# Eleven dummy matmuls in place of eight, and head 0's maxima and shift row ahead of the output weights and head 2's queries

## The chip, the cores and the metric

The program runs on all 8 cores of one Trainium2 chip. Every core works on its own 256 of the 2048 tokens and no core waits for another. The time of a run is that of the slowest core, in microseconds (us). Cores 0 to 3 are one die, cores 4 to 7 the other.

## The reference

One transformer layer over `x` of 2048 tokens by 128, in float32, with 8 heads and low-rank (32-wide) queries and keys:

```
c_q, c_kv = x @ W_DQ + b_DQ, x @ W_DKV + b_DKV
q = concat(c_q @ W_UQ + b_UQ, c_q @ W_QR + b_QR)          per head
k = concat(c_kv @ W_UK + b_UK, x @ W_KR + b_KR)
o = softmax(q k^T / sqrt(160)) @ (c_kv @ W_UV + b_UV)
x = layernorm(x + o @ W_O + b_O)
x = layernorm(x + (silu(x wg^T) * (x wu^T)) wd^T)         wg, wu, wd from integers
```

## The kernel before

The key side is folded into the queries, so that all heads share one set of keys of 64 features (32 latent, 32 rotary) over the 2048 tokens. For head h a query matrix `q` (256 tokens) is made by one matmul (`queries`, L583); its high part goes to `q_hh` (ScalarE, L332) and its low part to `q_hl` (VectorE, L431).

For every head two things are then done. First the maxima: 8 **pieces** (`piece`, L623), each 128 tokens by 512 keys, go into the two banks of `mscore` in turn, and VectorE reduces each (`maximum`, L412); a piece may overwrite a bank only when its maximum is done. From the 8 maxima VectorE forms the head's **shift** (L417, L424), TensorE turns it into a row (`rows`, L630), and ScalarE copies the row into `q_hm` (L369). Second the **scores** (L655, L656): 4 steps of 8 matmuls a head (steps are numbered g = 0 to 31), which need the row; the exponential (ScalarE, L384); and the contraction with the values (`contract`, L668), two steps together.

Pieces run a head ahead of the scores: 0 to 7 are head 0's, 8 to 15 head 1's. The order in every engine's queue is written out by hand, and each queue is worked off in that order, waiting on semaphores. The stretch ahead of the loop is what the diff touches:

- TensorE: dummy matmuls (`warm`, L568), the product of the query weights (L682), the query latent `cq` (L687, needs the first chunk of `xT`), keys 0 (`keys`, L576), queries 0, then keys 1 to 3, pieces 0 to 7, the query biases (`query_biases`, L604), queries 1 and 2 and the values (`values`, L590: 16 small transposes into bank 2), all interleaved. Then the first half of the output weights (`output_weights`, L597: 4 heads of `uv2` by `wo`, into `ctx_ps`), two pieces, the row of head 0, scores 0, two pieces, scores 1 and the second half of the output weights. This last waits on `wvo_ok` 1, for both halves use `ctx_ps`:

```
            pe.wait_ge(wvo_ok, 1)
            output_weights(1, range(HEADS // 2))
```

- ScalarE: high keys (`keys_hi`, L324), float keys (`keys_f`, L327), the identity (L354), queries 1 and 2, the values (L359), the row of head 0 (L369), the first half of the output weights (L363), and in the loop the exponentials, with the second half behind that of g = 1.
- VectorE: the maxima and, behind maximum 2, the query biases `u` (L490).
- GpSimd: low keys (`keys_lo`, L263), then the high parts of queries 1 and 2 (L270, L275).

`values(c)` waits for at least three chunks of `k_f`, since the transposes write into bank 2, from which the third chunk is read. In the loop, contractions 0 and 1 follow at g = 1, behind pieces 12 and 13, scores 2 and pieces 14 to 17.

Of the kernel before, what the change touches and what calls it, by code (L numbers as in the profile page):

```python
# [16 lines left out]
def attention_ffn(nc, x, xT, latw, qw, wqr, vw, bo, ffw, out):  # L17
# [8 lines left out]
    T, D = x.shape  # L26
    S = xT.shape[0] * xT.shape[2]
    HEADS, R = wqr.shape[1], wqr.shape[2]
# [8 lines left out]
    KT = S // P  # L37
    CH = 512
    NC = S // CH
# [12 lines left out]
    NP = 4  # L52


    WARM_START, WARM_NORM = 8, 8
    assert D == P and TT == 2 and NC == 4


# [8 lines left out]
    Q_EARLY = 3  # L67
# [10 lines left out]
    with ctx:  # L78
# [34 lines left out]
        ident = sb("ident", [P, P])  # L113
        ident_r = sb("ident_r", [P, P], F32R)
# [8 lines left out]
        vals = sb("vals", [P, KT, FEAT])  # L123
# [36 lines left out]
        misc = ps("misc", [P, CH])  # L160
# [4 lines left out]
        const, filled = sem("const"), sem("filled")  # L165
# [36 lines left out]
        def bank(n):  # L202

            return (score[0], score[1], mscore)[n // 2][:, (n % 2) * CH:(n % 2 + 1) * CH]

        def query_ps(hd):

            return misc[:, T:2 * T] if hd == 2 else misc[:, 0:T]

        def queries_due(hd):  # L210

            return max(hd + 1, Q_EARLY) if hd else 1

        def row_ps(hd):

# [100 lines left out]
        @block.scalar  # L316
        def _(act):
            act.dma_start(qw_sb[:, :], qw).then_inc(in_qw, 16)
            act.dma_start(wqr_sb[:, :, :], wqr).then_inc(in_qr, 16)

            def keys_hi(c):

                act.wait_ge(k_ps, c + 1)
                nc.scalar.activation(k_hi2[:, chunk(c)], bank(c), ACT.Identity, bias=bk_sb).then_inc(khi_ok, 1)  # L324

            def keys_f(c):
                nc.scalar.activation(k_f[:, chunk(c)], bank(c)[0:FEAT, :], ACT.Identity, bias=bk_sb[0:FEAT]).then_inc(kf_ok, 1)  # L327

            def queries(hd):

                act.wait_ge(q_ps, queries_due(hd))
                nc.scalar.copy(q_hh[:, head_cols(hd)], query_ps(hd)).then_inc(qhh_ok, 1)  # L332


            act.wait_ge(wq_ps, 1)
            wq_out = misc[0:RB, 0:HEADS * RB].rearrange("p (h c) -> p h c", h=HEADS)
            for r in range(2):
                nc.scalar.copy(wq[:, :, r, 0:R], wq_out[:, :, 0:R]).then_inc(wq_ok, 1)
            nc.scalar.copy(uw[:, :], wq_out[:, :, R]).then_inc(wq_ok, 1)

            act.wait_ge(cq_ps, 1)
            nc.scalar.activation(cq[:, :], ctx_ps[0:RB, 0:T], ACT.Identity, bias=bdq_sb[0:RB]).then_inc(cq_ok, 1)
            keys_hi(0)
            queries(0)
            keys_hi(1)
            keys_hi(2)
            keys_f(0)
            keys_hi(3)
            keys_f(1)
            keys_f(2)  # L350
            keys_f(3)

            act.wait_ge(const, CONST_ALL)
            nc.scalar.mul(ident_r[:, :], ident[:, :], 0.5).then_inc(ident_ok, 1)  # L354
            queries(1)
            queries(2)

            act.wait_ge(val_ps, KT)
            nc.scalar.copy(vals[:, :, 0:R], bank(2).rearrange("p (t c) -> p t c", t=KT)).then_inc(vals_ok, 1)  # L359

            def output_weights(n):
                act.wait_ge(wvo_ps, n + 1)
                nc.scalar.copy(wvo[:, n * HEADS // 2:(n + 1) * HEADS // 2, 0:D],  # L363
                               ctx_ps[0:CR, :].rearrange("p (h d) -> p h d", h=HEADS // 2)).then_inc(wvo_ok, 1)

            def shift_row(hd):

                act.wait_ge(row_ok, hd + 1)
                nc.scalar.copy(q_hm[FEAT:FEAT + 1, head_cols(hd)], row_ps(hd)).then_inc(row_in, 1)  # L369

            def context(hd):

                act.wait_ge(pv_ok, (hd + 1) * STEPS)
                nc.scalar.copy(ctx_sb[:, hd, :], ctx_ps[0:CR, 0:T]).then_inc(ctx_ok, 1)  # L374

            shift_row(0)
            output_weights(0)
            for g, (hd, s) in enumerate(STEP):

                act.wait_ge(score_ok, g + 1)  # L380
                if g >= NP:

                    act.wait_ge(pv_ok, g - NP + 1)
                nc.scalar.activation(p_f[g % NP][:, :], score[g % 2][:, :], ACT.Exp, scale=SCALE).then_inc(pf_ok, 1)  # L384
                if s == 0 and hd:
                    context(hd - 1)
                if g == 1:
                    output_weights(1)
                if s == ROW_STEP and hd + 1 < HEADS:
                    shift_row(hd + 1)  # L390
                if queries_in(g) is not None:
                    queries(queries_in(g))

            nc.scalar.activation(junk[:, :], mhalf[:, 0:1], ACT.Silu)  # L394
            context(HEADS - 1)

            for t in range(TT):

                act.wait_ge(x1T_ps, t + 1)
                nc.scalar.copy(x1T_hi[:, t * P:(t + 1) * P], (ctx_ps, misc)[t][:, 0:P]).then_inc(x1T_ok, 1)  # L400
            for k in range(HT):
                act.wait_ge(gate_ok, k + 1)
                nc.scalar.activation(sil[:, k, :], bank(2 * k)[:, 0:T], ACT.Silu).then_inc(sil_ok, 1)

        @block.vector
        def _(dve):
# [78 lines left out]
            queries_lo(0)  # L485
            for n in range(HP):
                maximum(n)
                if n == 2:
                    dve.wait_ge(u_ps, 1)
                    nc.vector.tensor_scalar(u[:, :, :], ctx_ps[:, T:T + TILES].rearrange("p (t h) -> p h t", h=HEADS),  # L490
                                            2.0, None, ALU.mult).then_inc(u_ok, 1)
# [73 lines left out]
        def _(pe):  # L565
# [8 lines left out]
            def keys(c):  # L574
                pe.wait_ge(in_x[c], 16)
                nc.tensor.matmul(bank(c), wk_sb, xT_sb[:, chunk(c)], start=True, stop=True).then_inc(k_ps, 1)  # L576

            def queries(hd):
                if hd < Q_EARLY:
                    weights, latent = wq[:, hd], cq[:, :]  # L580
                else:
                    weights, latent = wq_parts[:, hd - Q_EARLY], cq_parts[:, :]
                nc.tensor.matmul(query_ps(hd), weights.rearrange("p a b -> p (a b)"), latent,  # L583
                                 start=True, stop=True).then_inc(q_ps, 1)

            def values(c):

                pe.wait_ge(kf_ok, max(c + 1, 3))
                for t in range(c * KT // NC, (c + 1) * KT // NC):
                    nc.tensor.transpose(bank(2)[:, t * R:(t + 1) * R], k_f[0:R, t * P:(t + 1) * P],  # L590
                                        ident[0:R, 0:R]).then_inc(val_ps, 1)

            def output_weights(n, heads):

                for h in heads:
                    hd = n * HEADS // 2 + h
                    last = nc.tensor.matmul(ctx_ps[0:CR, h * D:(h + 1) * D], uv2_sb[:, hd, :], wo_sb[:, hd, :],  # L597
                                            start=True, stop=True)
                if h == HEADS // 2 - 1:
                    last.then_inc(wvo_ps, 1)  # L600
# [7 lines left out]
            def piece(n):  # L608

                hd, k = divmod(n, HP)
                c, t = divmod(k, TT)
                tile = hd * TT + t

                pe.wait_ge(qhh_ok, hd + 1)
                if n > 1:

                    pe.wait_ge(piece_max, n - 1)
                if hd == 0:  # L620

                    pe.wait_ge(khi_ok, c + 1)
                nc.tensor.matmul(bank(4 + n % 2), q_hh[:, tile * P:(tile + 1) * P], k_hi2[:, chunk(c)],  # L623
                                 start=True, stop=True).then_inc(piece_ok, 1)
# [67 lines left out]
            pe.wait_ge(wqr_ok, WQR_ALL)  # L692
            queries(0)
            keys(1)
            keys(2)


            piece(0)
            piece(1)
            keys(3)  # L700
            piece(2)
            query_biases()
            piece(3)

            pe.wait_ge(qlo_ok, 1)
            queries(1)
            piece(4)
            queries(2)
            pe.wait_ge(const, CONST_ALL)
            piece(5)  # L710
            for c in range(3):
                values(c)
            piece(6)
            values(3)
            piece(7)

            pe.wait_ge(u_ok, 1)
            pe.wait_ge(in_vw, 16)
            output_weights(0, range(HEADS // 2))
            for n in pieces_at[0][:PRE[0]]:  # L720
                piece(n)
            pe.wait_ge(ident_ok, 1)
            rows(0)

            pe.wait_ge(filled, 5)
            scores(0)
# [2 lines left out]

            pe.wait_ge(vals_ok, 1)  # L730
            scores(1)

            pe.wait_ge(wvo_ok, 1)
            output_weights(1, range(HEADS // 2))
# [119 lines left out]
```

## Time and profile before

| | us |
|---|---|
| median of two runs (123.27 and 123.78) | 123.53 |
| the profiled execution, whole | 122.81 |
| its slowest core (core 2), first to last instruction | 120.9 |
| its fastest core (core 3) | 117.7 |

The profiled execution has 1.9 us around the span of its slowest core. The profile names the engines PE (TensorE matmul), PEld (its weight loads), DVE (VectorE), ACT (ScalarE), POOL (GpSimd) and SP (the queue that issues most DMAs). PE is busy for 111.1 of the 120.9 us on core 2, DVE for 64.7, ACT for 53.3 and POOL for 16.5.

### The profile page before, as it was taken

How to read it: one execution, taken by the hardware profiler on the slowest of the kernel's cores; microseconds unless marked ns; L12 is line 12 of the kernel's file. 1: busy time of each engine (PE TensorE's matmuls, PEld its weight loads, DVE VectorE, ACT ScalarE, POOL GpSimd, SP SyncE). 2: the span in 40 equal slices, each digit the busy share in tenths (PEclk: the TensorE clock that was granted, in tenths of full speed). 3: DMA queues.
4: the chain of work that ended last, by engine and by line, in shares of the span. 5: the costliest groups of instructions: out<-in, count | busy, mean ns of one | idle time of the engine just before them, and what ended most of it. 6: DMA issues, size and time to landing. Idle time of an engine off the chain costs nothing.

```text
span 120.9 us, 1975 instructions; the slowest of 8 cores (117.7 to 120.9 us)
## 1 busy us (share of the span) xinstructions
PE 111.1 (92%) x744; PEld 79.7 (66%) x745; DVE 64.7 (54%) x163; ACT 53.3 (44%) x80; POOL 16.5 (14%) x33
## 2 busy tenths in 40 slices
PE   6899998998999999999999999999999999976840
PEld 2334576994777685877778586777859768742830
DVE  5105647349484936677397666739455202026451
ACT  3067921444173445437344543735434476360500
POOL 4235997000010001001000100100000000002010
PEclk9999955579999999999999999999999999999999
DMA  0999501000000000000000000000000000000001
GB/s 23 289 287 284 206 0 28 5 0 0 0 0 0 3 5 0 0 0 5 0 3 0 0 0 5 0 0 0 0 5 0 0 0 0 5 0 0 0 0 43
DMA packets 2092, 3.62 MB, mean 30 GB/s; under 512 B 257, under 2 KB 1123, under 8 KB 2084
## 3 DMA queue, kind: packets, MB, share of 16 engines
q1 hardware_dynamic: 1896, 3.21, 9.0%
q10 hardware_dynamic: 188, 0.30, 0.7%
q8 instruction: 6, 0.10, 0.3%
q14 instruction: 2, 0.02, 0.0%
HBM read 3.14 MB, written 0.13 MB: 27 GB/s over the span
## 4 chain that ended last, share of the span: by engine, by line
PE 81%; issue 7%; DMA 4%; ACT 2%; DVE 2%; POOLq 1%; POOL 1%; SPq 0%; DVEq 0%
PE ctx_ps L668 23%; PE mscore L623 16%; PE score L655 15%; PE score L656 13%; DMA xT_sb<-in_xT 4%; PE score L576 3%; PE misc L676 2%; PE ctx_ps L597 2%; PE misc L583 2%; PE score L590 1%; PE misc L630 1%; ACT L394 1%; ACT p_f L384 1%; POOLq L78 1%; PE score L676 1%
## 5 line engine op out<-in xcount | busy, mean ns | idle before, releaser
L412 DVE TENSOR_REDUCE mx_part<-mscore 128x1 f32<-128x512 f32 x64 | 41.5, 686 | 29.8 <-PE mscore L623 29.5
L384 ACT ACTIVATE p_f<-score 128x1024 f32<-128x1024 f32 x32 | 32.7, 1025 | 21.2 <-PE score L656 21.2
L655 PE MATMUL score<-q_hl,k_hi 128*128 128x256 f32 x128 | 34.9, 304 | 0.5 <-issue 0.5
L656 PE MATMUL score<-q_hm,k_lo 65*128 65x256 f32 x128 | 33.1, 291 | 0.0
L668 PE MATMUL ctx_ps<-p_f,vals 128*64 128x256 f32 x256 | 31.2, 385 | 0.0
L655 PEld LDWEIGHTS score<-q_hl,k_hi 128*128 128x128 f32 x128 | 25.4, 199 | 4.3 <-issue 3.8
L656 PEld LDWEIGHTS score<-q_hm,k_lo 65*128 65x128 f32 x128 | 25.5, 200 | 0.5
L623 PE MATMUL mscore<-k_hi,q_hh 128*128 128x512 f32 x64 | 25.2, 450 | 0.6 <-DVE mx_part L412 0.3
L668 PEld LDWEIGHTS ctx_ps<-p_f,vals 128*64 128x64 f32 x256 | 16.9, 136 | 10.9 <-issue 3.4
L623 PEld LDWEIGHTS mscore<-k_hi,q_hh 128*128 128x128 f32 x64 | 11.5, 202 | 5.0 <-issue 4.9
L270 POOL CAST q_hl<-q_hh 64x256 fp32r<-64x256 f32 x8 | 3.2, 402 | 56.4 <-ACT q_hh L332 56.4
L369 ACT CAST q_hm<-misc 1x256 fp32r<-1x256 f32 x7 | 2.5, 360 | 12.2 <-PE misc L630 12.2
L443 DVE RECIPROCAL rden<-misc 128x1 f32<-128x1 f32 x14 | 1.6, 155 | 10.3 <-PE misc L676 10.3
L374 ACT COPY ctx_sb<-ctx_ps 97x256 f32<-97x256 f32 x8 | 3.0, 370 | 8.6 <-PE ctx_ps L668 8.6
L314 POOL TENSOR_TENSOR rstd<-veps,mhalf 128x2 f32<-128x2 f32 x2 | 1.4, 700 | 38.4 <-DVE veps L470 38.4
L431 DVE TENSOR_TENSOR q_hl<-misc,q_hh 64x256 fp32r<-64x256 f32 x8 | 3.4, 427 | 5.6 <-ACT q_hh L332 5.4
L568 PE MATMUL mscore<-busy_w 128*128 128x512 bf16 x15 | 5.3, 513 | 1.1 <-DVE wvo L478 1.1
L263 POOL TENSOR_TENSOR k_lo<-k_f,k_hi 64x512 fp32r<-64x512 f32 x4 | 5.0, 1264 | 1.5 <-ACT k_f L327 1.4
L676 PEld LDWEIGHTS misc<-wvo,ctx_sb 97*128 97x128 f32 x28 | 4.1, 190 | 0.4
L676 PE MATMUL misc<-wvo,ctx_sb 97*128 97x129 f32 x28 | 4.3, 274 | 0.0
L455 DVE SCALAR_TENSOR_TENSOR resid<-misc,rden,resid 128x128 f32<-128x128 f32 x14 | 4.2, 343 | 0.0
L332 ACT CAST q_hh<-misc 128x256 fp32r<-128x256 f32 x8 | 2.9, 373 | 2.8 <-PE misc L583 2.8
(98 smaller groups left out, 81.3 us busy)
## 6 DMA issues: line engine op xcount, KB each, us to landing
xT_sb<-in_xT SPq DMA_DIRECT2D x4, 256.0 KB, 5.8
vw_sb<-in_vw SPq DMA_DIRECT2D x1, 900.0 KB, 9.0
wint<-in_ffw SPq DMA_DIRECT2D x1, 576.0 KB, 10.5
qw_sb<-in_qw ACTq DMA_DIRECT2D x1, 264.0 KB, 4.3
resid<-in_x SPq DMA_DIRECT2D x1, 128.0 KB, 9.4
out<-resid SPq DMA_DIRECT2D x2, 64.0 KB, 1.6
wq_parts<-wq_lo SPq DMA_DIRECT2D x1, 82.5 KB
latw_sb<-in_latw SPq DMA_DIRECT2D x1, 81.5 KB, 4.2
```

Source lines behind the costliest of these rows:

```text
L263: nc.gpsimd.tensor_tensor(k_lo1[0:FEAT, chunk(c)], k_f[:, chunk(c)], k_hi2[0:FEAT, chunk(c)], ALU.subtract).then_inc(klo_ok, 1)
L384: nc.scalar.activation(p_f[g % NP][:, :], score[g % 2][:, :], ACT.Exp, scale=SCALE).then_inc(pf_ok, 1)
L412: nc.vector.reduce_max(mx_part[:, hd * TT + t, c:c + 1], bank(4 + n % 2), AX.X).then_inc(piece_max, 1)
L431: nc.vector.tensor_tensor(q_hl[FEAT:P, head_cols(hd)], query_ps(hd)[FEAT:P, :], q_hh[FEAT:P, head_cols(hd)], ALU.subtract).then_inc(qlo_ok, 1)
L455: nc.vector.scalar_tensor_tensor(out=resid[:, t, :], in0=outp(hd, t)[:, 0:D], scalar=rden[:, n:n + 1], in1=resid[:, t, :], op0=ALU.mult, o ...
L568: nc.tensor.matmul(dst, busy_w[:, :], busy_w[:, 0:1].to_broadcast([P, CH]), start=True, stop=True)
L576: nc.tensor.matmul(bank(c), wk_sb, xT_sb[:, chunk(c)], start=True, stop=True).then_inc(k_ps, 1)
L623: nc.tensor.matmul(bank(4 + n % 2), q_hh[:, tile * P:(tile + 1) * P], k_hi2[:, chunk(c)], start=True, stop=True).then_inc(piece_ok, 1)
L655: nc.tensor.matmul(o, k_hi2[:, kt], q_hl[:, head_cols(hd)], start=True, stop=False)
L656: last = nc.tensor.matmul(o, k_lo1[:, kt], q_hm[:, head_cols(hd)], start=False, stop=True)
L668: last = nc.tensor.matmul(ctx_ps[half:half + FEAT, 0:T], vals[:, A * s + a, :], p_f[g % NP][:, a * T:(a + 1) * T], start=(s == 0 and a < 2 ...
L676: nc.tensor.matmul(outp(hd, t), ctx_sb[:, hd, t * P:(t + 1) * P], wvo[:, hd, :], start=True, stop=True).then_inc(outp_ok, 1)
```

## The change

TensorE runs eleven dummies ahead of its first real matmul instead of eight. Its order up to the loop is rewritten: pieces are placed sooner between the keys, only half of the values stand ahead of the row of head 0 and the other half behind it, and queries 2 and the first half of the output weights move behind scores 1. The other engines' orders follow: ScalarE makes the identity first, the queries 1 between float keys 1 and 2, the values behind the row, and queries 2 and the first half of the output weights behind the exponential of g = 1. VectorE makes `u` behind maximum 5. All queries now use the same half of `misc`, so the queries 2 wait until the low part of queries 1 is taken.

```diff
-    WARM_START, WARM_NORM = 8, 8
+    WARM_START, WARM_NORM = 11, 8
-            return misc[:, T:2 * T] if hd == 2 else misc[:, 0:T]
+            return misc[:, 0:T]
-            return max(hd + 1, Q_EARLY) if hd else 1
+            return hd + 1
@@ ScalarE
+            act.wait_ge(const, CONST_ALL)
+            nc.scalar.mul(ident_r[:, :], ident[:, :], 0.5).then_inc(ident_ok, 1)
             act.wait_ge(wq_ps, 1)
...
             keys_f(1)
+            queries(1)
             keys_f(2)
             keys_f(3)
-
-            act.wait_ge(const, CONST_ALL)
-            nc.scalar.mul(ident_r[:, :], ident[:, :], 0.5).then_inc(ident_ok, 1)
-            queries(1)
-            queries(2)
-
-            act.wait_ge(val_ps, KT)
-            nc.scalar.copy(vals[:, :, 0:R], bank(2).rearrange("p (t c) -> p t c", t=KT)).then_inc(vals_ok, 1)
...
             shift_row(0)
-            output_weights(0)
+            act.wait_ge(val_ps, KT)
+            nc.scalar.copy(vals[:, :, 0:R], bank(2).rearrange("p (t c) -> p t c", t=KT)).then_inc(vals_ok, 1)
...
                 if g == 1:
+                    queries(2)
+                    output_weights(0)
                     output_weights(1)
@@ VectorE
-                if n == 2:
+                if n == 5:
@@ TensorE
             queries(0)
             keys(1)
-            keys(2)
-
-
             piece(0)
             piece(1)
+            keys(2)
+            piece(2)
+            piece(3)
             keys(3)
-            piece(2)
+            piece(4)
+            piece(5)
             query_biases()
-            piece(3)
 
             pe.wait_ge(qlo_ok, 1)
             queries(1)
-            piece(4)
-            queries(2)
+            piece(6)
+            piece(7)
             pe.wait_ge(const, CONST_ALL)
-            piece(5)
-            for c in range(3):
-                values(c)
-            piece(6)
-            values(3)
-            piece(7)
-
-            pe.wait_ge(u_ok, 1)
-            pe.wait_ge(in_vw, 16)
-            output_weights(0, range(HEADS // 2))
+            values(0)
+            values(1)
             for n in pieces_at[0][:PRE[0]]:
                 piece(n)
             pe.wait_ge(ident_ok, 1)
+            pe.wait_ge(kf_ok, NC)
             rows(0)
+            values(2)
+            values(3)
...
             pe.wait_ge(vals_ok, 1)
             scores(1)
+
+            pe.wait_ge(qlo_ok, 2)
+            queries(2)
+
+            pe.wait_ge(u_ok, 1)
+            pe.wait_ge(in_vw, 16)
+            output_weights(0, range(HEADS // 2))
```

## Rows read from the trace of the kernel before

**Rows 1.** The page: busy time of the engines, as shares of the span.

```profile
PE 111.1 (92%) x744; PEld 79.7 (66%) x745; DVE 64.7 (54%) x163; ACT 53.3 (44%) x80; POOL 16.5 (14%) x33
```

**Rows 2.** Spans of the two slowest cores that the text follows, with mean granted clock.

```profile
core 2: 120.9 us, clock 0.958
...
core 7: 120.6 us, clock 0.963
```

**Rows 3.** Timeline of PE, core 7 (start us, us long): latent, first score, first contraction.

```profile
7.46 0.59 PE L687 MATMUL ctx_ps<-xT_sb,latw_sb 128*33 128x256 f32 x2 [1.76 <-DMA xT_sb<-in_xT]
...
23.01 0.36 PE L655 MATMUL score<-q_hl,k_hi 128*128 128x256 f32 x1 [0.50 <-issue]
...
30.03 1.95 PE L668 MATMUL ctx_ps<-p_f,vals 128*64 128x256 f32 x16
```

**Rows 4.** Busy time by stretch, core 2; the third number from the end is the clock.

```profile
15.00:27.00 12.00, 11.50 (x58) 9.89 (x59) 6.12 (x12) 3.96 (x7) 5.34 (x8) 0.57 0.03 8
```

**Rows 5.** The same stretch on core 7.

```profile
15.00:27.00 12.00, 11.50 (x64) 9.19 (x64) 7.05 (x14) 5.17 (x10) 6.63 (x9) 0.72 0.03 10
```

**Rows 6.** Timeline of PE, core 2, ahead of the output weights.

```profile
1.06 3.60 PE L568 MATMUL mscore<-busy_w 128*128 128x512 bf16 x8 [1.06 <-DVE wvo L478]
...
6.17 0.59 PE L687 MATMUL ctx_ps<-xT_sb,latw_sb 128*33 128x256 f32 x2 [0.24 <-DMA xT_sb<-in_xT]
...
7.75 0.70 PE L583 MATMUL misc<-cq,wq 33*128 33x256 f32 x2
8.38 1.98 PE L576 MATMUL score<-xT_sb,latw_sb 128*128 128x512 f32 x4
...
14.49 0.49 PE L623 MATMUL mscore<-k_hi,q_hh 128*128 128x512 f32 x1
14.92 1.00 PE L590 MATMUL score<-ident,k_f 32*128 32x32 f32 x12
15.85 0.80 PE L623 MATMUL mscore<-k_hi,q_hh 128*128 128x512 f32 x1
16.57 0.63 PE L590 MATMUL score<-ident,k_f 32*128 32x32 f32 x4
17.13 0.80 PE L623 MATMUL mscore<-k_hi,q_hh 128*128 128x512 f32 x1
```

**Rows 7.** Timeline of PE, core 2, from the output weights to the first contraction.

```profile
17.73 1.91 PE L597 MATMUL ctx_ps<-vw_sb 128*97 128x128 f32 x8
19.29 1.20 PE L623 MATMUL mscore<-k_hi,q_hh 128*128 128x512 f32 x2
20.29 0.41 PE L630 MATMUL score<-ident_r,shift 128*1 128x128 f32 x2
21.20 0.55 PE L655 MATMUL score<-q_hl,k_hi 128*128 128x256 f32 x1 [0.50 <-issue]
...
23.04 1.05 PE L623 MATMUL mscore<-k_hi,q_hh 128*128 128x512 f32 x2
...
25.60 1.18 PE L597 MATMUL ctx_ps<-vw_sb 128*97 128x128 f32 x8
26.53 0.71 PE L623 MATMUL mscore<-k_hi,q_hh 128*128 128x512 f32 x2
...
28.03 0.93 PE L623 MATMUL mscore<-k_hi,q_hh 128*128 128x512 f32 x2
...
30.30 1.95 PE L668 MATMUL ctx_ps<-p_f,vals 128*64 128x256 f32 x16
```

**Rows 8.** Timeline of ACT, core 2.

```profile
12.31 1.82 ACT L327 ACTIVATE k_f<-score,latw_sb 64x512 f32<-64x512 f32 x3
...
25.84 1.02 ACT L384 ACTIVATE p_f<-score 128x1024 f32<-128x1024 f32 x1 [1.54 <-PE score L656]
26.81 0.59 ACT L363 COPY wvo<-ctx_ps 97x512 f32<-97x512 f32 x1
```

**Rows 9.** Timeline of DVE, core 2: the shift of head 0, two instructions.

```profile
18.97 0.45 DVE L424 TENSOR_SCALAR shift<-mx,u 128x1 fp32r<-128x1 f32 x2
```

## The prediction

> **What bounds the kernel now.** I read the page first: TensorE is busy for 92% of the slowest core's span and no other engine for more than 54% [rows 1]. Then the spans of the cores. They differ although all do the same work, and the slowest sets the time: cores 2 and 7 come last [rows 2]. The timeline says where they lose it. From the start of the first contraction to the end, core 2 takes 120.9 - 30.3 = 90.6 us and core 7 120.6 - 30.03 = 90.6 us [rows 2, 3, 7]. So the rest of the kernel costs the same on both, and the diff doesn't touch it; whatever the change does is read off the moment at which the first contraction starts.
>
> Ahead of that moment two things matter. The first is the order of one in-order queue: TensorE has to have computed all maxima of head 0 before the row and the scores, and the output weights lie between the last piece and the row, so that the row starts at 20.29 although the shift was ready at 18.97 + 0.45 = 19.42 [rows 7, 9]. Behind the row TensorE stands until ScalarE has copied it (0.50 us of it idle ahead of the first score matmul [rows 7]). The second is the clock. In the stretch from 15 to 27 us the mean grant is 0.57 on core 2 and 0.72 on core 7 [rows 4, 5]. With two levels, 1 and 0.5, that is (1 - 0.57) x 2 x 12 = 10.3 us at 1.2 GHz on core 2 and 6.7 us on core 7. The price is seen in the same work: two pieces and a score step take 25.60 - 23.04 = 2.56 us on core 2 at 1.2 GHz and 28.03 - 26.53 = 1.50 us at 2.4 GHz [rows 7]. Core 7 comes late for another reason: its first chunk of `xT` held the latent up until 7.46 us, against 6.17 on core 2 [rows 3, 6].
>
> **Three more dummies.** Eight take 3.60 us, 0.45 each [rows 6], so eleven end at about 1.06 + 11 x 0.45 = 6.0, less what a clock that has risen by then gives back. Behind them come the products of the query weights, some 0.6 us. On core 7 all of it hides under the wait until 7.46; on core 2, under the wait until 6.17, all but 0.1 to 0.4 us [rows 3, 6]. I take 0.05 on core 2 and 0 on core 7. A core whose data come earlier pays up to 0.9, but it is not the slowest.
>
> **The maxima of head 0.** From queries 0 to piece 7 TensorE takes 17.13 - 7.75 = 9.38 us [rows 6]. Out of this stretch go queries 2 (8.38 - 7.75 = 0.63), twelve transposes (15.85 - 14.92 = 0.93), four more (17.13 - 16.57 = 0.56), and the part that piece 6 cost for being at half clock, 0.72 - 0.43 = 0.29 [rows 6]. That leaves 6.97, and piece 7 starts at 7.80 + 6.97 = 14.8, 2.4 us earlier. From piece 7 to the end of the shift it was 19.42 - 17.13 = 2.29 [rows 6, 9], so the shift is ready at 17.1.
>
> What stands between: the first eight transposes wait until three chunks of `k_f` are made. ScalarE makes three in 1.82 us [rows 8], and queries 1 now stand before the third; I place its end at 15.5, half a microsecond after piece 7 has left. Eight transposes (0.7), pieces 8 and 9 (20.29 - 19.29 = 1.0 at half clock [rows 7], a little less for the part at full) bring TensorE to 17.1 as well: queue and shift arrive together. Row at 17.15; it takes 0.41. The other eight transposes cost between 0.56 and 1.12 at half clock (once or twice the row of four [rows 6]); I take 1.0, and they cover ScalarE's copy of the row. **Scores 0 start at 18.5 instead of 21.2**, 2.7 us earlier, and on core 7 1.25 later than on core 2, at 19.75 instead of 23.01 [rows 3, 7].
>
> **What is deferred, and the new wait.** Queries 2 (0.45 to 0.63) and the first output weights (19.29 - 17.73 = 1.56 at half clock, 26.53 - 25.60 = 0.93 at full [rows 7]) now come behind scores 1. Right behind them stands the second half, and it waits for ScalarE's copy of the first, which is queued behind the exponential of g = 1 and queries 2's copy. That chain is: exponential 0.24 after scores 1 leave (25.84 - 25.60) and 0.97 long (26.81 - 25.84), some 0.35 for the queries, 0.59 for the copy, and 0.1 to be seen: 2.3 us [rows 7, 8]. TensorE has 1.4 to 1.5 us of work for it, so **0.9 us of standing still is new**. Queued behind it are pieces 12 and 13, scores 2, pieces 14 to 17 and the first contraction. On VectorE the low part of queries 2 waits for the same ScalarE copy, but ends before piece 12 gets there. On GpSimd the high part of queries 2 moves later with head 1's main part behind it; the scores of head 1 are several microseconds away, no cost. SP issues nothing that is moved: its queue keeps its place, as the parts it copies come from GpSimd ahead of queries 1. ScalarE's identity moves ahead, into time in which it waited for its first matmul.
>
> **The sum.** Core 2: scores 0 at 18.5, a step at half clock (23.04 - 21.20 = 1.84) to 20.35, two pieces and a step (2.56) to 22.9, less 0.1 if the clock comes back just ahead of it, then 2.3 for the chain and 0.95 for the second half: piece 12 at 26.05 against 26.53 [rows 7]. The contraction follows at the distance it has now (30.30 - 26.53 = 3.77, set by VectorE's four maxima), so the span falls by 0.5 to 120.4. This supposes that the half clock ends some 3 us sooner than now, about where it ended on core 7 (its first score matmul at 23.01 took 0.36, not 0.55 as on core 2 [rows 3, 7]), since in the new order nothing but dense scores and pieces fills the time from 18.5. Core 7: scores 0 at 19.75, a step to 21.6, two pieces and a step 2.56 at half clock, of which the part behind 23.1 goes double, to 23.65, then 2.3 and 0.95: piece 12 at 26.9, contraction at about 30.6 against 30.03. **Its span rises by 0.5 or 0.6, to 121.2**, and it becomes the slowest. So the gain of 2.7 us at the scores is spent thrice: 1.4 on the deferred work, 0.9 on the new wait, and the rest on scores that now run where the clock is at half, in place of waits and output weights that ran there.
>
> Against the profiled execution's own 120.9 that is +0.3: 122.81 + 0.3 = 123.1. The median is 0.7 above this execution, which gives 123.8. If the higher runs owe their height to a core with core 2's trouble, the change takes 0.5 off it; if to late data as on core 7, it adds 0.5. I take the middle, **123.4 us**, no measurable change (a difference under 2% can't be told from none here). Its own range is 122.4 to 124.3.
>
> **Rivals.** (1) *The clock stays at 2.4 GHz, or falls only where nothing dense runs.* For it: more dummies, pieces in pairs, the gaps filled. Against it: the new stretch from keys 3 to the row holds the same short matmuls that wait for VectorE and ScalarE, with half a microsecond more standing before the transposes. Then core 7 has scores 0 at about 19.3, 0.95 for the step, 1.5 for pieces and step, 2.3 and 0.95 for the chain, contraction at 28.7: 1.3 earlier, span 119.3, time 121.3 to 122.0, say 121.6. The Trainium skill, TensorE: Matmul & The Clock Gate, section "What's actually happening", has the throttled state as the default, which activity releases; by that, added activity would help this rival, and the fall here on a TensorE that the page calls 92% busy shows that its busy time is not the same thing. The same page, "A second HAM failure mode: psum-queue depth-cycling", speaks for the forecast: a TensorE that idles shortly and often between groups loses the clock, which is what the pieces still do.
>
> (2) *Slower: the half clock lasts longer on the late core.* On core 7 the output weights of head 0 to 3 ran at half clock just before the clock came back; this dense fp32 block now comes 4 us later. If the clock there returns only after about 10 us, as on core 2 [rows 4], scores 1 end at 24.15, queries and output weights take 0.85 + 1.56, the copy 0.9 and the second half 1.1 to 1.3: contraction 2.2 later, span 122.8, time 124.7 to 125.4. It decides if core 7's stretch holds more than some 8 us at half clock.
>
> (3) *The wait at the second output weights doesn't arise*, because ScalarE gets through sooner than my chain says. Then 0.9 less on every core: 122.5.
>
> **Chances.** Forecast 0.60, rival 1 0.18, rival 2 0.12, rival 3 0.10. The range that leaves out no more than 2 in 10 takes in most of rivals 1 and 2: 121.5 to 124.7. Faster by over 2% (below 121.1) needs rival 1 on all cores with early data or without the wait: 0.07. Slower by over 2% (above 126.0) needs more than rival 2: 0.03. The rest, 0.90, is within.
>
> **What would show it.** Right: the first score matmul near 18.5 on a core with early data, the row directly behind pieces 8 and 9, an idle time of 0.7 to 1.1 us on TensorE ahead of the second block of L597 that ends with ScalarE's L363, a grant of 0.5 for 3 to 7 us from about 15 us, and 90.6 us from the first contraction to the end. Wrong: no stretch at half clock, a first contraction before 28.5 on the slowest core, or a longer stretch than now. A different tail would also make it wrong, as nothing in the trace gives a reason for one.

## The result

The change makes the kernel slower: 127.61 us median of 12 runs (127.24 to 128.0) against 123.78 us of 10 (123.17 to 125.22), a ratio of 1.031 with a 95% interval of 1.026 to 1.035. I had forecast 123.4 us and at most 124.7. A ratio here leaves out, where it can, executions in which a whole die lags at a lower clock, and so can differ from the quotient of two medians.

First the cores of the profiled execution after (span, mean granted clock):

```profile
core 0: 125.5 us, clock 0.921
core 1: 125.7 us, clock 0.923
core 2: 120.4 us, clock 0.963
```

Before, the slowest core had 120.9 us and a mean clock of 0.958 [rows 2]. After, core 2 needs 120.4, the very figure of the prediction, while five others need 125.4 to 125.7 and the last two 123.7 and 124.0. Which core is the quick one changes: over all executions of the change core 2 took 119.1 to 125.7 us. The same program, the same work, 5 us apart: so the order of the work is not the whole of it, and the clock column says where to look. The granted clock on the slowest core (page of the profile, 40 slices):

```profile
PEclk9999985555999999999999999999999999999586
```

There are two places: four slices early in the kernel and a new one near the end. The same by stretch on core 1 (busy time of PE, PEld, DVE, ACT, POOL; then the clock, third from the end), which answers to the mean of 0.57 and 0.72 over 12 us before [rows 4, 5]:

```profile
17.00:31.00 14.00, 13.18 (x57) 11.41 (x58) 4.62 (x8) 4.54 (x7) 4.66 (x7) 0.52 0.02 7
31.00:35.00 4.00, 3.23 (x21) 1.70 (x20) 3.10 (x7) 1.03 (x1) 0.00 (x0) 0.96 0.00 0
112.00:116.00 4.00, 2.53 (x13) 1.27 (x12) 2.38 (x11) 0.53 (x2) 0.71 (x1) 1.00 0.00 0
116.00:121.00 5.00, 4.81 (x28) 4.62 (x27) 1.65 (x5) 1.16 (x3) 0.00 (x0) 0.66 0.00 0
```

(1 - 0.52) x 2 x 14 makes 13.4 us at 1.2 GHz, and 0.3 more behind 31, where core 2 had 10.3 before. And from 116 to 121, in the feed-forward part, another (1 - 0.66) x 2 x 5 = 3.4 us.

TensorE's timeline on core 1, which is to be laid beside [rows 6, 7] (lines left out are marked by dots):

```profile
4.99 0.70 PE L680 MATMUL misc<-qw_sb 128*33 128x33 f32 x16
6.62 0.59 PE L685 MATMUL ctx_ps<-xT_sb,latw_sb 128*33 128x256 f32 x2 [0.92 <-DMA xT_sb<-in_xT]
...
15.61 0.65 PE L588 MATMUL score<-ident,k_f 32*128 32x32 f32 x8 [0.47 <-ACT k_f L327]
16.19 0.73 PE L621 MATMUL mscore<-k_hi,q_hh 128*128 128x512 f32 x2
17.14 0.28 PE L628 MATMUL score<-ident_r,shift 128*1 128x128 f32 x2 [0.22 <-DVE shift L422]
17.36 0.85 PE L588 MATMUL score<-ident,k_f 32*128 32x32 f32 x8
18.14 0.58 PE L653 MATMUL score<-q_hl,k_hi 128*128 128x256 f32 x1
...
20.01 1.05 PE L621 MATMUL mscore<-k_hi,q_hh 128*128 128x512 f32 x2
...
22.70 1.22 PE L581 MATMUL misc<-cq,wq 33*128 33x256 f32 x2
23.85 2.02 PE L595 MATMUL ctx_ps<-vw_sb 128*97 128x128 f32 x8
26.55 2.02 PE L595 MATMUL ctx_ps<-vw_sb 128*97 128x128 f32 x8 [0.68 <-ACT wvo L358]
28.23 1.20 PE L621 MATMUL mscore<-k_hi,q_hh 128*128 128x512 f32 x2
...
33.39 1.95 PE L666 MATMUL ctx_ps<-p_f,vals 128*64 128x256 f32 x16
```

Up to 22.7 the plan holds: the wait for the float keys, the row at 17.1, scores 0 at 18.1. Then queries 2, the output weights, the new wait of 0.68 for ScalarE's copy, the other half. All of it is at half clock, and so are pieces 12 and 13 and scores 2; the clock is back only at about 31.3. From the row at 17.14 to the end of the first block of output weights at 25.87 TensorE shows no idle time, and yet the clock stays at half. The first contraction starts at 33.39, against 30.30 before [rows 7]. On core 2 of the same execution:

```profile
18.26 0.58 PE L653 MATMUL score<-q_hl,k_hi 128*128 128x256 f32 x1
...
22.27 0.41 PE L653 MATMUL score<-q_hl,k_hi 128*128 128x256 f32 x1
22.80 0.70 PE L581 MATMUL misc<-cq,wq 33*128 33x256 f32 x2
...
25.22 1.11 PE L595 MATMUL ctx_ps<-vw_sb 128*97 128x128 f32 x8 [0.68 <-ACT wvo L358]
26.09 0.71 PE L621 MATMUL mscore<-k_hi,q_hh 128*128 128x512 f32 x2
...
29.86 1.95 PE L666 MATMUL ctx_ps<-p_f,vals 128*64 128x256 f32 x16
```

Here the clock came back just ahead of queries 2 (0.70 long, not 1.22), after 4.4 us of scores and pieces without a gap, and everything behind ran at 2.4 GHz. The two cores have the same order and differ by 3.5 us in the moment of the first contraction. I call queries 2, the first block of output weights and the wait behind it *the break* in the scores and pieces. On core 2 the clock is back ahead of the break. On core 1 it isn't, though the scores and pieces have lasted 4.6 us there, and it comes back only in the scores and pieces that follow the break.

The tail: core 2 takes 120.4 - 29.86 = 90.5 us from the first contraction, as both cores of before did; core 1 takes 125.7 - 33.39 = 92.3, **1.7 us more**. Its timeline there:

```profile
111.56 1.90 PE L566 MATMUL mscore<-busy_w 128*128 128x512 bf16 x8
114.49 0.33 PE L777 MATMUL ctx_ps<-ident,resid 128*128 128x128 f32 x1 [1.02 <-DVE resid L472]
...
116.45 0.28 PE L786 MATMUL score<-x1T_hi,wffn_lo 128*128 128x256 f32 x1
...
117.12 0.41 PE L790 MATMUL score<-x1T_lo,wffn_hi 128*128 128x256 f32 x1
```

TensorE stands for 1.0 us behind its dummies and for 0.5 us again ahead of the first feed-forward matmul, and a little later the clock falls: the matmuls' spacing goes from 0.12 to 0.21 us. Six of the eight cores had this fall in the feed-forward part (all but 2 and 6); in the profiled execution before it came after TensorE's last matmul, if at all, so that it cost nothing.

So the loss on the slowest core of the profiled executions, 125.7 - 120.9 = 4.8 us, is 3.1 us at the first contraction and 1.7 in the tail. The medians are 3.8 apart, since the profiled execution before (122.81) lay 0.7 to 1.0 us below the medians of that kernel (123.53 and 123.78).

### The profile page after: what moved, and what is told of

It reads as the page before. It is cut to its first block, busy times and chain, and to the rows that moved or that the text cites. A ratio compares the mean times of both kernels' runs of the same rounds, so it can differ in the third digit from the quotient of the medians.

```text
span 125.7 us, 1982 instructions; the slowest of 8 cores (120.4 to 125.7 us)
## 1 busy us (share of the span) xinstructions
PE 114.4 (91%) x748; PEld 82.7 (66%) x748; DVE 64.3 (51%) x163; ACT 53.7 (43%) x80; POOL 16.6 (13%) x33
## 4 chain that ended last, share of the span: by engine, by line
PE 77%; issue 8%; DVE 4%; DMA 4%; ACT 3%; POOLq 1%; POOL 1%; SPq 0%; DVEq 0%
PE ctx_ps L666 22%; PE score L653 15%; PE mscore L621 13%; PE score L654 13%; DMA xT_sb<-in_xT 4%; PE ctx_ps L595 3%; DVE mx_part L410 3%; PE score L574 2%; PE misc L581 2%; PE misc L674 2%; PE misc L628 1%; ACT L392 1%; ACT p_f L380 1%; PE score L588 1%; POOLq L78 1%
## 5 line engine op out<-in xcount | busy, mean ns | idle before, releaser
L653 PE MATMUL score<-q_hl,k_hi 128*128 128x256 f32 x128 | 35.6, 308 | 0.0
L654 PE MATMUL score<-q_hm,k_lo 65*128 65x256 f32 x128 | 33.8, 295 | 0.0
L653 PEld LDWEIGHTS score<-q_hl,k_hi 128*128 128x128 f32 x128 | 26.0, 203 | 3.7 <-issue 3.1
L654 PEld LDWEIGHTS score<-q_hm,k_lo 65*128 65x128 f32 x128 | 26.1, 204 | 0.5
L621 PE MATMUL mscore<-k_hi,q_hh 128*128 128x512 f32 x64 | 24.4, 444 | 1.0 <-DVE mx_part L410 0.6
L566 PE MATMUL mscore<-busy_w 128*128 128x512 bf16 x19 | 5.9, 470 | 1.1 <-DVE wvo L476 1.1
L441 DVE RECIPROCAL rden<-misc 128x1 f32<-128x1 f32 x14 | 1.6, 155 | 10.3 <-PE misc L674 10.3
L566 PEld LDWEIGHTS mscore<-busy_w 128*128 128x128 bf16 x19 | 2.1, 117 | 4.0 <-issue 1.9
L595 PE MATMUL ctx_ps<-vw_sb 128*97 128x128 f32 x16 | 4.0, 432 | 0.7 <-ACT wvo L358 0.7
L595 PEld LDWEIGHTS ctx_ps<-vw_sb 128*97 128x97 f32 x16 | 3.4, 278 | 1.7 <-ACT wvo L358 1.0
## 6 DMA issues: line engine op xcount, KB each, us to landing
resid<-in_x SPq DMA_DIRECT2D x1, 128.0 KB, 9.3
```

Of the source, the lines that this page charges most:

```text
L566: nc.tensor.matmul(dst, busy_w[:, :], busy_w[:, 0:1].to_broadcast([P, CH]), start=True, stop=True)
L653: nc.tensor.matmul(o, k_hi2[:, kt], q_hl[:, head_cols(hd)], start=True, stop=False)
L654: last = nc.tensor.matmul(o, k_lo1[:, kt], q_hm[:, head_cols(hd)], start=False, stop=True)
```

## The experiments

Each kernel was timed beside the kernel before on the same chip; the first four share one series, the next four a second, the last four a third. The kernel before had medians of 123.75, 123.69 and 124.16 us in the three, and the change itself was timed in none of them (its 127.61 belongs to the result above), so a difference between series is sure only to some tenths of a microsecond.

**1. The three dummies alone.**

```diff
 (kernel before)
-    WARM_START, WARM_NORM = 8, 8
+    WARM_START, WARM_NORM = 11, 8
```

> The kernel before with eleven dummies instead of eight, nothing else. Order theory (the new order cuts TensorE's gapless stretch of scores and pieces short by queries 2, the output weights and the wait between their halves, so that the clock, once fallen, comes back about 3.4 us later on the worst core): the dummies are not the cause, 123.4 to 124.4 us, ratio 0.995 to 1.005, longest half-clock stretch still about 10 us. Dummy theory (the three dummies move the fall or the return of the clock): at least half of the loss is here, 125.5 us or more, with half-clock stretches above 12 us.

Measured: 123.2 us against 123.75, ratio 1.007 [0.997, 1.017]. The dummies don't cause the loss: the longest half-clock stretch of the profile is still 10.2 us (core 0). Its ten executions lie between 122.8 and 123.53 us, the nineteen of the kernel before between 121.62 and 127.89; whether the three dummies take off the highest ones, so few can't show.

**2. The new order with eight dummies.**

```diff
 (kernel after)
-    WARM_START, WARM_NORM = 11, 8
+    WARM_START, WARM_NORM = 8, 8
```

> The changed kernel with eight dummies. Order theory: still 127.0 to 128.0 us, stretches at half clock of up to 13.7 us on the worst cores. Dummy theory: back near 124 us.

Measured: 130.63 us (127.21 to 131.22), ratio 1.055 [1.042, 1.069]. Both ranges missed: the loss is not gone, and it is larger. The three dummies protect the new order: with eight, four executions of six had a core of 128.6 us or more, with eleven none of the twelve of the result and one of six in experiment 6. The profiled execution is the lowest of the six (127.21 us); its slowest cores show what the order theory forecast, 13.7 us at half clock and the fall in the tail. What can befall a core besides, its core 1 shows, whose data came late (123.5 us, so it isn't the slowest); TensorE's timeline and the stretches:

```profile
7.26 0.59 PE L685 MATMUL ctx_ps<-xT_sb,latw_sb 128*33 128x256 f32 x2 [1.75 <-DMA xT_sb<-in_xT]
7.78 1.37 PE L574 MATMUL score<-xT_sb,latw_sb 128*128 128x512 f32 x2
9.08 1.22 PE L581 MATMUL misc<-cq,wq 33*128 33x256 f32 x2
```

```profile
8.00:15.00 7.00, 7.00 (x11) 3.08 (x11) 1.72 (x3) 2.21 (x5) 2.48 (x5) 0.54 0.84 273
15.00:21.00 6.00, 5.31 (x26) 2.94 (x24) 4.78 (x11) 3.94 (x7) 4.21 (x4) 0.97 0.01 2
21.00:25.00 4.00, 4.00 (x25) 3.64 (x25) 2.45 (x5) 1.97 (x3) 2.66 (x3) 0.65 0.05 14
```

It waited 1.75 us for `xT` and then made its keys and queries at half clock (0.54 over 7 us; queries 0 took 1.22, not 0.70), before the clock fell a second time behind 21 us. Whether such an early loss makes the slowest cores of the other executions (up to 129.3 us) is not shown, as none of them was profiled.

**3. The output weights back ahead of scores 0.** The wait between the halves is gone with it.

```diff
 (kernel after, TensorE; the same move in ScalarE's queue)
             values(3)
+            pe.wait_ge(u_ok, 1)
+            pe.wait_ge(in_vw, 16)
+            output_weights(0, range(HEADS // 2))
             pe.wait_ge(filled, 5)
             scores(0)
...
             queries(2)
-            pe.wait_ge(u_ok, 1)
-            pe.wait_ge(in_vw, 16)
-            output_weights(0, range(HEADS // 2))
             pe.wait_ge(wvo_ok, 1)
             output_weights(1, range(HEADS // 2))
```

> The changed kernel, but the first output weights stand ahead of scores 0 again (behind values 3), and ScalarE copies them ahead of the first exponential; queries 2 stay behind scores 1. The wait between the halves is gone, and TensorE has no break from the row of head 0 on but a short one at queries 2. Order theory: first contraction of the worst core near 30 instead of 33.4 us, longest half-clock stretch 10 us or less, time 122.5 to 124.0 us. Rival (the short matmuls ahead of the row, which both kernels share in their new form, are what keeps the clock down, or the deferral has no part in it): 126.5 us or more, half clock still for 13.7 us.

Measured: 124.01 us, ratio 0.999 [0.994, 1.004]. Of the 3.9 us, 3.6 are back with this one move. Core 7, one of the two slowest at 122.0 us:

```profile
18.37 2.02 PE L595 MATMUL ctx_ps<-vw_sb 128*97 128x128 f32 x8
20.05 0.56 PE L653 MATMUL score<-q_hl,k_hi 128*128 128x256 f32 x1
...
24.55 0.70 PE L581 MATMUL misc<-cq,wq 33*128 33x256 f32 x2
25.18 1.11 PE L595 MATMUL ctx_ps<-vw_sb 128*97 128x128 f32 x8
...
29.82 0.44 PE L666 MATMUL ctx_ps<-p_f,vals 128*64 128x256 f32 x2
```

From 17.5 to 24.5 TensorE has transposes, output weights, scores, pieces and scores without a gap, and the clock is back at 24.4 although it was at half from 17.6 on. The longest half-clock stretch of any of its cores is 6.8 us, against 13.7. The rest up to 122.0 is the tail, which has the fall here too, on four cores: 122.0 - 29.82 = 92.2 us.

**4. The wait filled, the order kept.**

```diff
 (kernel after, TensorE)
             output_weights(0, range(HEADS // 2))
+            pe.wait_ge(piece_max, HP + PRE[1])
+            warm(bank(4), 2)
             pe.wait_ge(wvo_ok, 1)
```

> The changed kernel with two dummy matmuls in the wait between the two halves of the output weights, so that TensorE doesn't stand still there while the order stays. Order theory in its narrow form (it is the idle 0.7 us that keeps the clock down): the clock comes back up to 3.4 us sooner, 124.0 to 125.5 us. In its wide form (the fp32 queries and output weights with their gaps keep it down too): 126.5 to 127.8 us. Dummy theory: no change, 127.6.

Measured: 125.38 us, ratio 1.010 [1.001, 1.019], in the narrow form's range. Two dummies in a wait of 0.7 us take back 2.2 of the 3.9 us. The first contraction of its cores came at 31.6 us at the latest, against 33.4, and the half clock lasted 10.2 us at most. The profiled execution is the lowest of five, 1.2 us under the median, and none of its cores had the fall in the feed-forward part; how the 2.2 us of the median divide is therefore not shown.

**5. The weights back, and twelve dummies in the tail.**

```diff
 (kernel of experiment 3)
-    WARM_START, WARM_NORM = 11, 8
+    WARM_START, WARM_NORM = 11, 12
```

> The changed kernel with the first output weights back ahead of scores 0, and twelve dummies instead of eight ahead of the first normalised tokens' transposes, where TensorE stands for 1.0 us while the row statistics are made. Tail theory (on cores whose clock falls in the feed-forward part, 1.5 to 1.7 us are lost after the first contraction, and the idle stretch ahead of it is why): no core needs more than 91 us from its first contraction to the end, worst span near 120.5, time 122.2 to 122.8 us against 124.0 without the four dummies. Rival (that fall is set by something earlier, or the dummies delay the transposes): 123.7 to 124.5 us.

Measured: 122.38 us, ratio 0.990 [0.985, 0.995], against 124.01 for experiment 3. All eight cores of the profile need 90.5 or 90.6 us from the first contraction to the end.

**6. The change as it is, with the twelve.** The same line, in the kernel after.

> The changed kernel with twelve dummies instead of eight at the normalisation, nothing else. If the loss of the change is made of two parts, 2.5 to 3 us ahead of the first contraction and 1.6 us in the tail, then 125.8 to 126.3 us. If the tail part is not due to the idle stretch: 127.4 to 127.8 us.

Measured: 126.25 us (126.0 to 130.47) against 123.69 for the kernel before, without an interval; that is 1.4 below the change, which was timed in another series. Its slowest core has the dummies and the transposes so:

```profile
111.65 2.78 PE L566 MATMUL mscore<-busy_w 128*128 128x512 bf16 x12
114.58 0.33 PE L777 MATMUL ctx_ps<-ident,resid 128*128 128x128 f32 x1 [0.15 <-DVE resid L472]
...
117.12 0.28 PE L785 MATMUL mscore<-x1T_hi,wffn_hi 128*128 128x256 f32 x1
```

The idle time ahead of the transposes is 0.15 instead of 1.02 us, the clock stays, and the first contraction at 33.47 leads to a span of 124.1. So the loss has the two parts, and within the tenths between series they add up.

**7. Short dummies where TensorE waits ahead of the row.** 192 columns each, into a bank whose keys have been read.

```diff
 (kernel of experiment 5, TensorE)
+            def fill(count):
+                pe.wait_ge(kf_ok, 1)
+                for n in range(count):
+                    nc.tensor.matmul(bank(0)[:, 0:192], busy_w[:, :], busy_w[:, 0:1].to_broadcast([P, 192]),
+                                     start=True, stop=True)
...
             query_biases()
+            fill(1)
             queries(1)
+            fill(1)
             piece(6)
+            fill(2)
             piece(7)
+            fill(6)
             values(0)
+            fill(2)
             values(1)
+            fill(2)
             for n in pieces_at[0][:PRE[0]]:
                 piece(n)
+                fill(2)
```

> As the kernel with the output weights back and twelve dummies in the tail, and with 18 short dummies (192 columns) between the query biases and the row of head 0, where TensorE waits shortly and often. If it is these short waits that let the clock fall (at 15 to 17 us in nearly all cores so far): most cores keep 2.4 GHz throughout, worst span 117.5 to 118.5, time 119.5 to 120.5 us. If the fall does not depend on this stretch: half clock as before, and 0.2 to 0.8 us lost for the dummies' own time: 122.5 to 123.3 us.

Measured: 120.56 us, ratio 0.976 [0.971, 0.981]. In the profiled execution no core fell to half clock before the tail; spans 117.5 to 118.7. The four executions took 120.46, 120.54, 120.58 and 133.82 us; in the last, which was not profiled, cores 0 and 1 needed 131.9 us at a mean clock of 0.82 and 0.83 and the other six 117.7 to 118.4. What happened there is open, and so is whether these dummies can bring it about.

**8. The kernel before with the deferral alone.**

```diff
 (kernel before, TensorE; the same move in ScalarE's queue)
             piece(7)
-            pe.wait_ge(u_ok, 1)
-            pe.wait_ge(in_vw, 16)
-            output_weights(0, range(HEADS // 2))
...
             scores(1)
+            pe.wait_ge(u_ok, 1)
+            pe.wait_ge(in_vw, 16)
+            output_weights(0, range(HEADS // 2))
             pe.wait_ge(wvo_ok, 1)
             output_weights(1, range(HEADS // 2))
```

> The kernel before with one part of the change alone: the first output weights behind scores 1 (with the wait for ScalarE's copy that follows from it), the order of head 0's maxima, the dummies and queries 2 as before. Order theory (output weights and their wait cut TensorE's gapless stretch): longest half clock 13 us or more on the worst core, 1.5 us or more later at the first contraction, 125.5 to 128 us. Rival (the new order of the maxima is what matters, with the deferral costing only its 0.7 us of waiting): 123.5 to 124.8 us.

Measured: 127.03 us (126.34 to 129.91), ratio 1.029 [1.018, 1.040]: one part of the change, put alone into the kernel before, costs as much as the whole. But it doesn't come by the same road: in the profiled execution, the lowest of five, the half clock of 13 us that I had forecast is missing, and the longest stretch was 10.2 us, as in the kernel before. Core 7:

```profile
19.37 0.77 PE L623 MATMUL mscore<-k_hi,q_hh 128*128 128x512 f32 x1 [0.45 <-DVE mx_part L412]
...
27.21 1.12 PE L597 MATMUL ctx_ps<-vw_sb 128*97 128x128 f32 x8 [0.68 <-ACT wvo L363]
...
31.84 1.95 PE L668 MATMUL ctx_ps<-p_f,vals 128*64 128x256 f32 x16
```

```profile
113.00:118.00 5.00, 4.55 (x23) 4.27 (x24) 1.55 (x6) 1.68 (x5) 0.00 (x0) 0.66 0.00 0
```

In this order the output weights had also covered VectorE's last maxima; without them piece 9 waits 0.45 us. With the new wait of 0.68, and the fall in the tail (0.66 from 113 to 118 us), its span is 124.0 though the half clock ahead of the first contraction lasts no longer than before. Against core 2 of the kernel before this core lost 1.5 us at the first contraction, of which the two waits are 1.1, and 1.6 in the tail. The slowest core, core 3 with 124.4 us, has another story: at half clock for 6.8 us only and with a tail of 90.6 us, it was late from the start, its queries 0 taking 1.22 us instead of 0.70:

```profile
9.32 1.22 PE L583 MATMUL misc<-cq,wq 33*128 33x256 f32 x2
```

The clock column shows 1.00 there, so it does not tell of this early slowness. The experiment shows that the deferral costs time in either order; it doesn't show that it makes the half clock longer in this one.

**9. The change whole, with the clock held up.** The kernel after with twelve in the tail and the 18 short dummies of experiment 7.

> The changed kernel whole, its deferred output weights and the wait included, with the 18 short dummies between the query biases and the row, and twelve in the tail. If the deferral costs much only because of the clock, then with the clock kept at 2.4 GHz only the wait's 0.7 us stay: 0.3 to 1.0 us above the kernel with the weights back (120.6), 120.9 to 121.6 us. If it costs 2.5 us or more at any clock: 123 us or more.

Measured: 121.52 us, ratio 0.973 [0.964, 0.983]. The deferral, which costs 3.6 to 3.9 us where the clock falls (experiments 3 and 6 beside 5), costs 1.0 us (121.52 - 120.56) where it doesn't. The two times are of different series, but the profiles agree: the first contraction of the eight cores came at 28.4 us in the median, against 27.6 in experiment 7.

**10. The old order with dummies between its pieces.** The kernel before with eleven and twelve dummies and short ones, one or two behind each step between the query biases and piece 7. They are 18, and not the 20 that the expectation names.

> The kernel before in its own order, with eleven dummies at the start, twelve in the tail, and 20 short ones between its pieces. If the clock is all that matters: 2.4 GHz kept, 119.8 to 121.2 us, the order of head 0's maxima worth less than 0.7 us. If the new order of the maxima is worth the 1.5 to 2.7 us by which scores 0 come earlier: 122 us or more.

Measured: 123.71 us (121.40 to 123.93) against 124.16, without an interval. The time lies where I had put the worth of the new order, but the reason is another, which I hadn't foreseen: the clock held on most cores, and in nine executions of ten one to three cores lost it. The slowest core of the profile, core 1:

```profile
12.00:15.00 3.00, 3.00 (x17) 1.64 (x15) 2.18 (x6) 2.93 (x6) 2.42 (x2) 1.00 0.76 236
15.00:18.00 3.00, 3.00 (x22) 1.95 (x20) 1.36 (x2) 0.76 (x3) 3.00 (x4) 0.87 0.01 4
18.00:21.00 3.00, 3.00 (x16) 1.94 (x15) 0.95 (x2) 0.59 (x1) 3.00 (x6) 0.50 0.09 26
```

PE is shown busy for all 3.00 us of the stretch ahead of the fall. This column can't tell whether the clock will hold. The one execution in which it held on all cores took 121.40 us, 0.8 above experiment 7 of another series: the one figure there is for the worth of the new order of the maxima at full clock.

**11. Nine short dummies instead of 18.** One behind piece 6, five behind piece 7, one behind the transposes, two behind piece 9.

> As the kernel with 18 short dummies, but with nine: one behind piece 6, five behind piece 7, one behind the first eight transposes, two behind piece 9. The 18 delay the row of head 0 by 0.6 to 0.9 us against cores without them. If nine are enough to keep the clock: 119.5 to 120.3 us. If not: some cores fall to half clock, 121.5 to 122.5 us.

Measured: 119.51 us, ratio 0.957 [0.947, 0.967].

**12. Six, in one place.**

```diff
 (kernel of experiment 5, TensorE, with fill as in experiment 7)
             piece(7)
+            fill(6)
             pe.wait_ge(const, CONST_ALL)
             values(0)
```

> Six short dummies only, all in the one long wait between piece 7 and the transposes (for k_f). If that wait of 0.47 us alone lets the clock fall: 119.3 to 120.2 us with the clock kept. If the fall comes from many short waits together: 121.5 to 122.5 us, as without dummies there.

Measured: 119.41 us (119.39 to 119.88), ratio 0.956 [0.943, 0.969], 4.4% under the kernel before. The spans of its eight cores lie between 116.8 and 118.0. The line of the granted clock from its profile page, and TensorE around the dummies on core 1:

```profile
PEclk9999999999999999999999999999999999999999
```

```profile
15.15 0.73 PE L627 MATMUL mscore<-k_hi,q_hh 128*128 128x512 f32 x2
15.73 0.68 PE L575 MATMUL score<-busy_w 128*128 128x192 bf16 x6
16.36 0.66 PE L594 MATMUL score<-ident,k_f 32*128 32x32 f32 x8
```

The dummies fill the 0.63 us in which the wait of 0.47 us for the float keys lay. This kernel is the fastest of all here, together with experiment 11. Six dummies at another place of the same order were not tried, so that the place matters, and not only their number, is likely but not shown.

## Why the prediction was wrong

**The moment of scores 0** was right: forecast 18.5 on a core with early data, measured 18.1 and 18.3; shift and queue arrive within 0.22 us of each other, and the transposes cover ScalarE's copy.

**The new wait** was right in its place and in kind: forecast 0.9, measured 0.68, ended by ScalarE's L358. The wait for the float keys, forecast 0.5, was 0.47.

**The sum for a core on which the clock comes back early** was right: forecast span 120.4, and core 2 of the profiled execution needs 120.4, with piece 12 at 26.09 (forecast 26.05) and the first contraction at 29.86 (29.82). That it meets to the tenth is in part luck: scores 0 came 0.24 us sooner than forecast, and what follows up to queries 2 took as much longer.

**The step that failed** is in "The sum": "This supposes that the half clock ends some 3 us sooner than now, [...] since in the new order nothing but dense scores and pieces fills the time from 18.5." From 18.5 to 22.7 that is so, and on core 2 it was enough. But I let the return of the clock hang on when the dense work starts, and took it for granted in the sum that the clock would be back ahead of the break. On core 1 after, the scores and pieces are cut at 22.7 by queries 2, the output weights and the wait, 4.6 us after scores 0. The clock wasn't back by then on seven of the eight cores: on six of them 13.7 us ran at half clock, on core 7 10.2. This cost 3.1 us at the first contraction. That the break does it, by way of the clock, is shown by moving it (experiment 3: 3.6 us back, half clock for 6.8 us at most), by filling its wait (experiment 4: 2.2 us back, 10.2 us at most) and by keeping it with the clock held (experiment 9: it costs 1.0 us). Experiment 8 doesn't show it, as the half clock grew no longer there.

What stays open is why one stretch brings the clock back and a like one doesn't. On core 2 of the kernel before it came back 4.7 us after the start of scores 0, and on core 2 after the change 4.4 us after it, while 4.6 us of the same did not do it on core 1. And breaks don't always stand in its way: on core 7 of the kernel before, the clock was back at 23.01 [rows 3], with output weights and a wait of 0.50 us in the 3.5 us ahead of it:

```profile
19.54 1.91 PE L597 MATMUL ctx_ps<-vw_sb 128*97 128x128 f32 x8
```

**The choice among rivals.** Rival 2 was this case in part: half clock longer, because the output weights are deferred. I priced it for the one core with late data and at a return after about 10 us, 124.7 to 125.4, and gave it 0.12. It holds for most cores, whatever their data, and goes to 13.7 us. I had looked for the slowest core among those of one execution; what counts is the worst that can befall any of eight, as the slowest sets the time in every execution. The spans of the change's cores lie between 117.6 and 126.1 us in changing places, and every execution had a core of 125.3 or more.

**The tail** was missed entirely; it is the second step that failed, a term put at nothing. I wrote that a different tail would make the prediction wrong "as nothing in the trace gives a reason for one". The trace held a warning. Here is core 2 of the kernel before:

```profile
111.39 0.33 PE L777 MATMUL ctx_ps<-ident,resid 128*128 128x128 f32 x1 [1.03 <-DVE resid L474]
```

TensorE stands for 1.0 us ahead of the transposes there as well, and some microseconds later the clock falls on cores 3, 4, 5 and 7 of that kernel, only after the last matmul. After, the fall cost 1.6 to 1.7 us on six cores, and four dummies take 1.4 us off the time (experiment 6) and 1.6 off experiment 3's (experiment 5). So in these profiles the loss doesn't come without the wait. Why the clock falls some 2 us behind it on these cores, and too late to matter on others, is not shown; in experiment 4's profile, with the same eight dummies, no core lost time by it.

**The dummies** I priced at next to nothing, and alone they are (experiment 1). In the new order they are worth 3 us in the median (experiment 2). I had not considered that they shorten TensorE's wait for late data; that this is how they help rests on one core of one execution.

The Trainium skill, TensorE: Matmul & The Clock Gate, section "A second HAM failure mode: psum-queue depth-cycling", tells of a kernel in which TensorE idles shortly but often between groups of matmuls, and the clock goes back and forth between its two levels. The trace agrees in that short waits are enough: none of TensorE's waits on the slowest core after was longer than 1.02 us between its first keys and its last matmul, and the clock fell twice. It differs in that here it took one wait and not many: with the wait of 0.47 us filled the clock held, the shorter ones left as they were (experiment 12). I had used this sentence for the fall and not for the return.

## What to carry to other kernels

Where a profile shows TensorE at half clock, ask of every reordering where it puts the breaks, not only how many microseconds of work stand ahead of whom: here a block with a wait in it, moved into the first dense stretch, cost 1.0 us where the clock held and 3.6 to 3.9 where it didn't. Fill short waits with dummy matmuls that write where nobody reads, first at the one or two places where the engine really stands (six short ones were worth as much as nine and more than eighteen), and do it ahead of judging an order, as the order's own worth, here about 1 us, is hidden under the clock's 3 to 4. With one time for eight cores, read the spans and clocks of all cores over several executions; the time is that of the unluckiest.

## What the hardware showed that I had not expected

- A single wait of 0.47 us, among shorter ones, decided whether the cores kept 2.4 GHz: with six dummies in it (0.63 us of them) all eight cores kept it up to the tail in the profiled execution, without them six of eight fell for 3.4 to 6.8 us (experiment 5; it differs from 12 in nothing else).
- Work without a gap doesn't bring the clock back by itself: on core 1 after, TensorE showed no idle time from 17.14 to 25.87 us and stayed at half clock until 31.3, while on core 2 it was back at 22.7, 4.4 us after scores 0.
- PE's busy time doesn't foretell it: the clock fell behind stretches shown busy for 3.00 of 3.00 us (experiment 10).
- Eight cores with one program spread over 5.3 us (120.4 to 125.7) in the profiled execution of the change, and over 1.2 us (116.8 to 118.0) when the clock is held (experiment 12); the arrival of the data is in both.
